# Scaling and result in a later step, and weighted values in two halves around the tile of maxima

**Trace summary.** How to read it: one execution, slowest core, us unless ns; L and a number is a source line. 1 busy time by engine, 2 the same in 40 slices (tenths; PEclk the granted TensorE clock), 3 DMA queues, 4 the chain that set the end, 5 groups by cost and what they waited for, 6 DMA issues and landing times.

```text
span 4672.1 us, 124111 instructions
## 1 busy us (share of the span) xinstructions
PE 4334.8 (93%) x53224; PEld 1680.0 (36%) x53224; DVE 3580.6 (77%) x3800; ACT 3147.0 (67%) x3914; POOL 3750.2 (80%) x2016
## 2 busy tenths in 40 slices
PE   7886999999999999999999999999999999999998
PEld 4552333333333333333333333333333333333333
DVE  3556787878878777878878787877878787887873
ACT  7873666666666666666666666666667666666665
POOL 0003888889888888889888888988888888988887
PEclk9996999999999999999999999999999999999999
DMA  9651201111111101111120111111110111111000
GB/s 257 167 164 29 43 14 38 27 35 32 35 30 24 40 17 38 27 35 30 29 36 16 39 25 39 27 35 30 28 37 14 38 27 35 32 28 30 16 14 18
DMA packets 172568, 195.73 MB, mean 42 GB/s; under 512 B 95120, under 2 KB 157680, under 8 KB 169840
## 3 DMA queue, kind: packets, MB, share of 16 engines
q1 hardware_dynamic: 167696, 163.69, 14.7%
q0 software_dynamic: 4320, 24.09, 3.0%
HBM read 110.64 MB, written 49.99 MB: 34 GB/s over the span
## 4 chain that ended last, share of the span: by engine, by line
PE 72%; DVE 13%; ACT 7%; issue 4%; DMA 3%; POOL 1%; SPq 0%; ACTq 0%; POOLq 0%; DVEq 0%
PE bank L746 36%; PE ring L714 12%; PE ring L729 10%; PE ring L701 9%; DVE maxes L1019 6%; DVE sums L1046 3%; DVE xbuf L1051 3%; ACT big L914 2%; PE ring L683 2%; DMA xbuf<-in_x 2%; ACT sums L799 1%; ACT qk L799 1%; ACT values L799 1%; PE ring L689 1%; ACT big L805 1%
## 5 line engine op out<-in xcount | busy, mean ns | idle before, releaser
L1019 DVE TENSOR_REDUCE maxes<-ring 128x2 f32<-128x896 f32 x2800 | 3024.9, 1090 | 814.7 <-PE ring L714 706.1
L589 POOL TENSOR_TENSOR sums<-sums,big 128x896 f32<-128x896 f32 x1568 | 3341.1, 2131 | 99.0 <-ACT big L914 0.5
L914 ACT ACTIVATE big<-ring 128x896 f32<-128x896 f32 (+1 forms) x2800 | 2560.4, 916 | 801.5 <-PE ring L729 755.9
L746 PE MATMUL bank<-big,values 64*64 64x448 f32 x22400 | 2595.2, 538 | 12.9 <-DVE sums L1041 12.9
L729 PE MATMUL ring<-qk 51*64 51x448 bf16 x11200 | 1029.3, 357 | 176.0 <-DVE maxes L1019 169.0
L714 PE MATMUL ring<-qk 48*64 48x448 bf16 x11200 | 1056.4, 368 | 60.0 <-DMA qk<-part_rows 25.9
L746 PEld LDWEIGHTS bank<-big,values 64*64 64x64 f32 x22400 | 806.2, 134 | 222.2 <-DVE sums L1041 35.1
L714 PEld LDWEIGHTS ring<-qk 48*64 48x64 bf16 x11200 | 320.4, 104 | 1073.6 <-ACT big L914 988.6
L729 PEld LDWEIGHTS ring<-qk 51*64 51x64 bf16 x11200 | 321.7, 104 | 1052.5 <-DVE maxes L1019 706.0
L701 PE MATMUL ring<-big,ones 128*32 128x448 f32 x4032 | 444.7, 542 | 0.0
L898 ACT ACTIVATE big<-ring 128x448 f32<-128x448 f32 x112 | 60.8, 543 | 461.6 <-PE ring L701 461.6
(11 more groups left out here) (88 smaller groups left out, 1562.6 us busy)
## 6 DMA issues: line engine op xcount, KB each, us to landing
xbuf<-in_x SPq DMA_DIRECT2D x17, 1568.0 KB, 11.2
big<-inverse_rows SPq DMA_DIRECT2D x224, 112.0 KB, 3.0
out<-xbuf SPq DMA_DIRECT2D x112, 224.0 KB, 2.0
xbuf<-in_x POOLq DMA_DIRECT2D x15, 896.0 KB, 7.8
conv_rows<-big SPq DMA_DIRECT2D x16, 784.0 KB, 5.6
big<-conv_rows SPq DMA_DIRECT2D x15, 784.0 KB, 4.4
xbuf<-in_x POOLq DMA_DIRECT2D x15, 672.0 KB, 8.3
qk<-part_rows SPq DMA_DIRECT2D x96, 98.0 KB
```

The source lines that it names most:

```text
L589: nc.gpsimd.tensor_tensor(acc, sl[0] if n == 0 else acc, sl[-1], ALU.add).then_inc(pool_added, 1)
L746: m = nc.tensor.matmul(banks[h][CH * b:CH * b + CH, 0:CW], v[parity(p)][keys, j, CH * b:CH * b + CH], probs[keys, j, b, :], start=(j == 0) ...
L914: nc.scalar.activation(slot(j, rows), ring[slot_of("score", p, s)][0:rows, :, 0:CW], ACT.Exp).then_inc(exp_done, 1)
L1019: nc.vector.tensor_reduce(maxes[0:rows, :, j, c], ring[slot][0:rows, :, 0:CW], AX, ALU.max).then_inc(reduced, 1)
```

**Starting point.**

- time, median of 3 runs: 4672.07 us (4670.31 to 4675.95)
- the profiled execution, its own time: 4673.85 us
- its span: 4672.1 us
- TensorE matmul busy: 4334.8 us, 93%
- VectorE busy: 3580.6 us, 77%
- ScalarE busy: 3147.0 us, 67%
- GpSimd busy: 3750.2 us, 80%
- matmuls of the weighted values (L746): 22400, busy 2595.2 us
- reduction of a tile to maxima (L1019): 2800, mean 1090 ns
- scaling (L1046): 112, mean 1396 ns
- result (L1051): 112, mean 1511 ns
- exponentials of a step (L914): 2800, mean 916 ns
- chain that ended last: TensorE 72%, VectorE 13%, ScalarE 7%

**Task.**

```python
def _L1_conv_ref(x, Wq, bq, Wk, bk, Wv, bv, gamma):
    b, c, h, w = x.shape              # 32, 64, 56, 56
    n = h * w                         # 3136
    xf = x.reshape(b, c, n)
    q = jnp.einsum('oc,bcn->bon', Wq, xf) + bq[None, :, None]   # 8 rows
    k = jnp.einsum('oc,bcn->bon', Wk, xf) + bk[None, :, None]   # 8 rows
    v = jnp.einsum('oc,bcn->bon', Wv, xf) + bv[None, :, None]   # 64 rows
    att = jax.nn.softmax(jnp.einsum('bcn,bcm->bnm', q, k), axis=-1)
    out = jnp.einsum('bcm,bnm->bcn', v, att)
    return gamma[0] * out.reshape(b, c, h, w) + x
```

**Modification.**

`scale` and `result` of a chunk both move to 31 steps after its last block, which is the step of the next chunk's task `z`. Store, conversion steps and GpSimd's places for the small subtractions are moved to fit. On TensorE, `weigh` is called twice in a step, each time for half of the 448 queries, with the tile between the two calls; block 0 of a chunk keeps its full width and is done in the first call.

```diff
--- before.py
+++ after.py
@@ -43,8 +43,8 @@
 Z_OUT_LAG = Z_LAG + 2
 Z_SUM_LAG = Z_LAG + 9
 COMBINE_LAG = PV_LAG
-SCALE_LAG = PV_LAG + 6
-OUT_LAG = PV_LAG + 7
+
+SCALE_LAG = OUT_LAG = Z_LAG + 25
 TAIL = OUT_LAG + 6
 RING = 3
 
@@ -63,8 +63,8 @@
 V_GROUPS = -(-BLOCKS // V_GROUP)
 
 
-X2_STEPS = [1, 3, 9, 11, 13, 15, 31]
-X2_BEHIND = [(0, 10, 0, 4), (1, 8, 4, 7)]
+X2_STEPS = [2, 8, 10, 12, 14, 16, 36]
+X2_BEHIND = [(0, 10, 0, 4), (1, 10, 4, 7)]
 
 
 UNIT_STEPS = [58, 83]
@@ -72,13 +72,13 @@
 SHIFT_STEPS = [-16, 7, 33, 53, 83, 108, 133]
 
 UNIT_MID, UNIT_OUT = 6, 13
-SHIFT_MID, SHIFT_OUT = 5, 9
+SHIFT_MID, SHIFT_OUT = 5, 10
 PARTS_STEP = UNIT_STEPS[-1] + UNIT_OUT + 2
 SPLITS = 3
 
 
 UNIT_BEHIND = [(1, 2, 5, 9), (1, 3, 5, 9)]
-SHIFT_BEHIND = [(1, 6, 4, 6), (0, 0, 3, 5), (0, 1, 4, 6), (0, 2, 1, 3), (0, 3, 4, 6), (0, 4, 4, 6), (0, 5, 4, 6)]
+SHIFT_BEHIND = [(1, 6, 5, 8), (0, 0, 4, 7), (0, 1, 5, 8), (0, 2, 2, 5), (0, 3, 5, 8), (0, 4, 5, 8), (0, 5, 5, 8)]
 
 FIRST_V = [2, 6, 10, 14, 18, 22]
 FIRST_SHIFT = 29
@@ -731,30 +731,39 @@
                                              qT[par][lo:lo + SCORE_ROWS, c * CW:(c + 1) * CW], start=True, stop=True)
                 m.then_inc(scores_ready, 1)
 
-            def weigh(p, s, last):
+            def weigh(p, s, last, part):
+
                 c, j = divmod(s, BLOCKS)
-                if j == 0 and (c > 0 or not is_first(p)):
+                if part == 0 and j == 0 and (c > 0 or not is_first(p)):
 
                     pe.wait_ge(combined, at(p, CHUNKS, c))
 
-                if last:
+                if last and part == 0:
                     pe.wait_ge(exp_done, at(p, STEPS, s + 1))
+
+                if j == 0 and part == 1:
+                    return
+                cols = slice(CW // 2 * part, CW // 2 * part + CW // 2) if j > 0 else slice(0, CW)
 
                 for h in range(2):
                     keys = slice(64 * h, 64 * h + 64)
                     for b in range(2):
-                        m = nc.tensor.matmul(banks[h][CH * b:CH * b + CH, 0:CW], v[parity(p)][keys, j, CH * b:CH * b + CH],
-                                             probs[keys, j, b, :], start=(j == 0), stop=(j == BLOCKS - 1))
-                m.then_inc(pv_done, 1)
+                        m = nc.tensor.matmul(banks[h][CH * b:CH * b + CH, cols], v[parity(p)][keys, j, CH * b:CH * b + CH],
+                                             probs[keys, j, b, cols], start=(j == 0), stop=(j == BLOCKS - 1 and part == 1))
+                if part == 1 or j == 0:
+                    m.then_inc(pv_done, 1)
 
             def body(p, carry, prep):
                 for s in steps_of(prep):
                     if s < STEPS:
                         score(p, s)
-                        if of_step := tile_of(p, s, prep):
-                            tile(*of_step)
-                    if (s >= PV_LAG or carry) and s - PV_LAG < STEPS:
-                        weigh(*back(p, s - PV_LAG), s >= STEPS)
+                    weighs = (s >= PV_LAG or carry) and s - PV_LAG < STEPS
+                    if weighs:
+                        weigh(*back(p, s - PV_LAG), s >= STEPS, 0)
+                    if s < STEPS and (of_step := tile_of(p, s, prep)):
+                        tile(*of_step)
+                    if weighs:
+                        weigh(*back(p, s - PV_LAG), s >= STEPS, 1)
                     for kind, q, n in tasks_at(p, s):
                         task(kind, q, n)
```

**Predicted.** TensorE was taken to set the pace, with VectorE close behind. From 4672 us, 225 for stalls and 85 for the tile came off, 85 for weight loads and 35 for slack were added: about 4480 us, range 4380 to 4620.

**Effect.** The edit saved 6.0% of the run time.

| | before | after |
|---|---|---|
| time, median of 4 runs | 4671.19 us (4669.84 to 4675.95) | 4391.21 us (4389.08 to 4394.52) |
| ratio after / before | | 0.940, 95% interval 0.9383 to 0.9416 |
| profiled execution: time, span | 4673.85 us, 4672.1 us | 4389.22 us, 4387.3 us |
| TensorE, VectorE, GpSimd busy | 93%, 77%, 80% | 96%, 85%, 86% |

What follows compares the result with a forecast made beforehand.

Steps and rivals of the forecast that it cites:

- the stalls: TensorE's scores where VectorE does scaling and result: 2.28 us lost per chunk, 2.0 expected to go, 225 us gained.
- scaling and result fit into VectorE's idle 4.06 us: VectorE while TensorE sums columns for the softmax: the moved instructions, 2.9 us by their means, fit this idle time.
- the doubled weight loads: TensorE's halved weighted values: busy loads double to 1612 us, 0.03 us a step not hidden, 85 us lost.
- the later tile: Tile some 0.37 us later: no wait for exponentials, 85 us back; less slack for VectorE's reduction, 35 us lost.
- GpSimd stays under the new pace: GpSimd, at 80% busy before the change, was claimed not to set the pace after it; no time term.

Runs made afterwards that it cites:

- the second part alone: The kernel after, but with scaling and result back at 24 and 25 steps after the chunk; halves with the tile between them and all other places kept: 4588.1 us.

**Why the prediction was right in direction and range, and 89 us too careful.**

The forecast was 4480 us, in a range of 4380 to 4620 us; measured were 4391 us, near its lower end. The main cause of the gain is the one that it named: scaling and result of a chunk kept VectorE from reducing a tile whose buffer TensorE needed for the next scores, and their new step is one in which VectorE has nothing to do. With the move of scaling and result and the new places of conversions and small subtractions, but TensorE's order as before, the kernel took 4466.2 us against 4669.8 us: 204 of the 280 us. TensorE's wait for the maxima fell from 169.0 to 2.1 us there. The new places without the move took 4617.7 us, so 50 us of the 204 can be had by them alone; the move on top of them is worth about 151 us, and the tile between the two halves another 75 to 79 us.

Point by point:

- Forecast: the stalls are 1.02 + 1.26 us per chunk, and about 2.0 of them go, 225 us. Nearly right. The time by which the scores came late behind the weighted values fell from 2.18 to 0.28 us a chunk, 1.9 x 112 = 213 us, and the time by 204 us.
- Forecast: scaling and result fit into VectorE's idle 4.06 us with 1.40 + 1.51 = 2.9 us. Their length was misjudged: in that step they take 1.80 + 2.40 = 4.20 us (means over all chunks 1.79 + 2.44 us), a little more than the idle time. That they don't hold TensorE up even so (it waits 3.0 us in all for maxima after the change) was in part luck. Standing one behind the other, the second nearly always meets a whole addition of GpSimd (111 of 112 results take over 2.2 us), and an instruction that meets one ends 0.48 us after it. The durations of before were not those of the instructions, but of the meeting: a scaling that began 0.74 us into an addition of 2.09 us took 1.83 us, and one that met none that was running took 0.67 us. The Trainium skill, SBUF — State Buffer, section "Who interferes with whom", says that a VectorE instruction with two inputs in SBUF contends with a GpSimd instruction that reads SBUF, as its second input comes through a read interface that the two share; the trace agrees, with these 1.83 and 0.67 us.
- Forecast: the doubled weight loads cost 0.03 us a step, 85 us. This is the term that was mis-sized most. With the halves in place, but the tile ahead of both, the kernel took 4469.8 us, against 4466.2 us with full-width passes: 3.6 us, no cost that can be told from none. The busy time of the loads went from 806 to 1571 us; eight of them take 0.33 us and a half pass takes 0.38 us, so they still fit under it. The trace of before had both numbers, 0.75 us for the pass and, in the weight loads' timeline, 0.33 us for the eight loads, so 0.33 us could have been compared with half of 0.75 us before any loss was put in. The Trainium skill, TensorEngine Tiling (Array Packing), section "Key Properties", says that tiles are independent and can load weights and multiply in parallel; the trace agrees, with eight loads of 134 ns each, over four quadrants, within 0.33 us.
- Forecast: the later tile gives 85 us back and costs 35 us, because the reduction has less slack. The net of 50 us was forecast too small: with the tile moved between the halves the kernel is 79 us faster than with the tile ahead of both. Of the cost, the time per chunk by which the scores came late behind the weighted values was 0.28 us in the kernel with full-width passes and 0.50 us after, 0.22 x 112 = 25 us against the forecast 35. That leaves some 104 us for the gain, against 85. It shows as the evened step: with the tile right behind the scores, the exponentials hold it in many steps (0.25 us behind the scores where it can be 0.19 us); with the tile between the halves the median step without other work takes 1.14 us instead of 1.20 us, the mean 1.19 us instead of 1.22 us.
- Forecast: GpSimd stays under the new pace. It does, at 86% busy.

The sum went by -225 + 85 - 85 + 35 = -190 us; measured is -204 + 4 - 79 = -279 us, where -204 holds the new places too. Of the 89 us missed, 81 are the price put on the weight loads, and 29 the net worth of the tile's place, less 21 us by which the stalls were overrated.

What the prediction didn't see: the new places of the conversions and small subtractions, which it gave no term of its own, are worth 50 us by themselves in the kernel before (4617.7 us), since they change when VectorE's two instructions meet GpSimd's additions: 49 of the 112 results met none and took 0.67 us, and their mean fell from 1.51 to 1.16 us. Once scaling and result had moved, the subtractions' new places were worth nothing: with them put back, the kernel took 4379.1 us, 12 us less than after. The conversions' places were not put back. So the parts don't add: the tile between the halves is worth 30 us while the stalls stand (4588.1 us against 4617.7 us), and 79 us once they are gone.

The rival for the main cause, that it hurt to have the two instructions in two steps, fell: with both in one step, 24 steps after the chunk, the kernel took 4743.1 us, slower than before the change. The step in which TensorE sums the columns for 3.9 us has room for 4.2 us of VectorE's work, and that one has not. That another late step would do as well was not tried; TensorE's stalls were waits for VectorE's maxima, though (169.0 us in all), and scaling itself waited only 3.0 us in all for its inputs, so that they came too early for their inputs doesn't explain them.

**What to carry to other kernels.**

- Where two engines run at nearly the same pace through a small ring of buffers, look in the timeline for the regular idle time of the one behind, here VectorE's 4.06 us while TensorE sums the columns, and put extra work there. In a step without such a task the same two instructions held TensorE up for as long as 3.4 us.
- Cutting a long matmul pass in two was free here, where the weight loads of a half are shorter than its matmuls (0.33 against 0.38 us), and it gives a place for a third piece of work that would otherwise wait for another engine. Compare these two numbers first; a half too short for its loads was not tried.
- A duration of a VectorE instruction with two SBUF inputs beside a busy GpSimd isn't a property of the instruction (here 0.67 us alone and up to 2.79 us for the result); check what it meets at the place where it is moved to.

**What the runs showed of the hardware beside it.**

The scaling took from 0.67 to 2.90 us over all these kernels with the same shape, 128x448 in float32. In the kernel before, 219 of the 224 scalings and results began while an addition of GpSimd was running, and 218 of these ended 0.48 to 0.49 us after it. Beginning ahead of an addition doesn't always help: after the change 17 of the 112 results began 0.21 or 0.22 us ahead of one and still took 2.78 or 2.79 us, its whole length with them.

TensorE's clock fell after long stalls in a part of the chunks. From the kernel with both in one step at 24: the wait for VectorE's maxima in one chunk, and 2 us after it. Columns are the stretch, its length, busy us of TensorE, weight loads, VectorE, ScalarE and GpSimd, the granted clock as a share of 2.4 GHz, and the DMAs' share and GB/s:

```profile
1370.70:1374.10 3.40, 0.03 (x4) 0.00 (x0) 3.40 (x3) 0.05 (x1) 1.89 (x1) 1.00 0.80 124
1374.20:1376.20 2.00, 2.00 (x24) 1.27 (x28) 1.20 (x2) 0.92 (x1) 0.39 (x1) 0.50 1.00 140
```

Here TensorE was idle for nearly all of 3.4 us, and then its clock was at 1.2 GHz. Over most of the execution, this kernel first and the one with the second part alone behind it:

```profile
1000.00:4200.00 3200.00, 2976.68 (x53268) 1809.39 (x53268) 2545.72 (x2570) 2124.48 (x2721) 2733.90 (x1480) 0.98 0.15 31
```

```profile
1000.00:4200.00 3200.00, 3051.18 (x55416) 1844.56 (x55410) 2584.97 (x2671) 2209.84 (x2832) 2846.55 (x1540) 1.00 0.15 32
```

With one wait of up to 3.4 us per chunk the mean grant is 0.98 of full speed, and with two shorter ones 1.00. So these stalls cost more than their length: 155 us between the two kernels for 108 us of added waits. The same 74728 matmul instructions were busy 4323.8 us in the one and 4270.9 us in the other, 53 us more, which is about the 47 us that the waits leave.
